# Layers: where the two halves of the value products of a tile stand in TensorE's order

## The chip, the cores and the metric

The kernel runs on one core of a Trainium2 chip. The metric is the device time of one execution in microseconds (us), from three runs of the kernel before; less is better.

## The reference

`x` has 8 sequences of 1024 rows and 256 columns, float32. Two blocks follow each other, each closed by a residual and a layer norm:

```python
x = _layernorm(x + attention(x, Wq, bq, Wk, bk, Wv, bv, Wo))   # 16 heads of 16, softmax over all 1024 keys
x = _layernorm(x + layers(x, ...))                             # DEPTH = 2 of the layer below
```

A layer of the second block, cut to what matters here (8 heads of 64, windows of 128 rows, each with the window before it):

```python
q, k, v = split(shift_token(x) @ wqkv)
q, k = rotary_xpos(l2norm(q) * qs, l2norm(k) * ksc)
sim = einsum('bhwid,bhwjd->bhwij', q * 8, look_around(k))      # own window and the one before
attn = softmax(where(mask, -max, sim))
o = einsum('bhwij,bhwjd->bhwid', attn, look_around(v))         # the value products
x = x + o @ wo
h = layernorm(shift_token(x)) * lg + lb
a, g = split(h @ w1 + b1)
x = x + (a * gelu(g)) @ w2 + b2
```

## The kernel before

The program has two passes. `attention_pass` makes the first block; the change does not touch it. `layers_pass` makes both layers of the second block in one stream of tiles: a tile is 128 rows (one window), `TILES` = 64 tiles a layer, `ALL` = 128 tiles in all. Eight of them make a sequence, and the first tile of each sequence (t = 0) has no window before it, so it has half the keys.

Every engine walks through one list of steps, made by `plan_layers`, and does the part of each step that is its own. The order in that list is written by hand: for each turn `s` of the loop it adds some 30 steps of several neighbouring tiles (`s - 3` is three tiles behind the one being loaded). So the place of a step in the list sets the order on each engine's queue, and the waits on semaphores do the rest. `phase` is `s % 4`; the MLP works on groups of four tiles, and its steps stand in certain phases only. One of the four `mlp_out` steps of a group (`mlp_out`, `s - 11`) stands in turns of phase 3, near the start of the turn.

The steps that matter here, for a tile n:

- `window_scores`, parts 0 and 1: the scores of heads 0 to 3 and 4 to 7, written to the two `pair_banks` of PSUM (L1060). VectorE adds the mask and takes the maximum of each head (L1259, four operations a part); PE may write a bank again once `max_done` says that its heads are done. `mlp_in` and `mlp_out` use the same two banks in turn.
- `exp`, parts 0 to 3: ScalarE's exponentials of two heads each (L1183).
- `invert` and `spread`: VectorE inverts the sums and widens them (`inv_wide`); PE transposes that in four pieces into `turn_bank` (L1075), and ScalarE copies it to `inv_rows` (L1189).
- `p_transpose`, parts 0 to 3: PE transposes two heads of probabilities into `turn_bank` (L1069), ScalarE copies them to `probs_t` (L1176).
- `attend`, parts 0 and 1: the value products of heads 0 to 3 and of heads 4 to 7, from `probs_t` and `v` into `attend_bank` (L1086). Each matmul writes 64 partitions. In the trace a part is 16 matmul records, 8 where t = 0.
- `o_split`: VectorE multiplies the attended values by `inv_rows` (L1274) once both parts are done.

All four `TURN_USES` (`turn_q`, `turn_k`, `p_transpose`, `spread`) share the single bank `turn_bank`, so PE's next use waits until ScalarE has copied the one before:

```python
if s.kind in TURN_USES and s.use:
    pe.wait_ge(turn_taken, s.use)
```

Of the kernel before, what the change touches and what calls it, by code (L numbers as in the profile page):

```python
# [651 lines left out]
def plan_layers():  # L652

    steps = []

    def add(kind, n, part=0):
        if (TILES if kind in ("load_x1", "finish_mean") else 0) <= n < ALL:
            steps.append(Step(kind, n=n, part=part))

    for k in range(STAGES):  # L660
        steps.append(Step("w_load", n=k))
    for s in range(-2, ALL + 14):
        phase = s % MGRP
        add("ln_apply", s - 5)
        add("window_scores", s - 2, 0)
        add("squares", s - 1)
        add("spread", s - 3)
        add("exp", s - 2, 0)
        add("exp", s - 2, 1)
        add("attend", s - 3, 0)  # L670
        if phase == 3:
            add("mlp_out", s - 11)
        add("p_transpose", s - 3, 3)
        add("rope_sin", s - 1)
        add("window_scores", s - 2, 1)
        if phase == 3:
            add("finish_mean", s - 11)
        add("ln_transpose", s - 5)
        add("load", s + 2)
        add("bias", s - 8)  # L680
        add("project_v", s - 2)
        add("attend", s - 3, 1)
        if phase == 0:
            add("finish", s - 11)
        add("exp", s - 2, 2)
        add("p_transpose", s - 2, 0)
        add("o_split", s - 3)
        add("rope_cos", s - 1)
        add("o_rest", s - 3)
        if phase == 1:  # L690
            add("load_x1", s - 9)
        if phase == 0:
            add("mlp_in", s - 8, 0)
        if phase == 1:
            add("finish", s - 10)
        if phase == 3:
            add("mlp_out", s - 10)
        if phase == 2:
            add("mlp_in", s - 10, 4)
        if phase == 3:  # L700
            add("finish_mean", s - 10)
        if phase == 3:
            add("mlp_out", s - 9)
        if phase == 1:
            add("mlp_in", s - 9, 2)
        add("p_transpose", s - 2, 1)
        add("h_transpose", s)
        if phase == 3:
            add("mlp_out", s - 8)
        add("wo", s - 3)  # L710
        if phase == 3:
            add("load_x1", s - 10)
        if phase == 1:
            add("mlp_in", s - 9, 3)
        if phase == 2:
            add("mlp_in", s - 10, 5)
        if phase == 0:
            add("mlp_in", s - 8, 1)
        add("y_stats", s - 4)
        add("turn_q", s - 1)  # L720
        add("exp", s - 2, 3)
        if phase == 3:
            add("load_x1", s - 8)
        add("project_k", s)
        add("turn_k", s - 1)
        add("project_q", s)
        if phase == 0:
            add("load_x1", s - 6)
        if phase == 0:
            add("finish", s - 12)  # L730
        add("p_transpose", s - 2, 2)
        if phase == 3:
            add("finish_mean", s - 8)
        if phase == 0:
            add("finish", s - 10)
        if phase == 3:
            add("finish_mean", s - 9)
        add("invert", s - 2)
        add("y_shift", s - 3)
        for k, at in enumerate(W_SPLIT_AT):  # L740
            if at == s:
                steps.append(Step("w_split", n=k))
                if k + STAGES < len(W_ORDER):
                    steps.append(Step("w_load", n=k + STAGES))
    return steps
# [49 lines left out]
def layers_pass(nc, both, x1_src, x2_scratch, out):  # L795


    with ExitStack() as ctx:
# [110 lines left out]

        def tiles():  # L910
            steps = plan_layers()
            counts, made, used, pair_uses, pair_of = {}, {}, {}, [], {}

# [584 lines left out]
```

## Time and profile before

| | |
|---|---|
| median of 3 runs | 4438.82 us (4437.38 to 4440.46) |
| the profiled execution's own time | 4440.72 us |
| its span, first to last instruction | 4438.9 us |
| mean granted clock of TensorE | 0.982 |
| PE busy | 4231.1 us (95%) |
| DVE busy | 3510.5 us (79%) |
| ACT busy | 3091.3 us (70%) |
| POOL busy | 2222.5 us (50%) |
| first and last spread copy of the layers (L1189) | 1842.4 and 4371.6 us |

PE is TensorE's matmuls, PEld its weight loads, DVE VectorE, ACT ScalarE, POOL GpSimd. Times are us after the first instruction. A row of the timeline gives start, duration, engine, line, operation, what it writes and reads and how many instructions were merged; in brackets stands the idle time of the engine before it and what ended it. A matmul's record includes its way through the array, so the end of one overlaps the start of the next: the pace is read from start to start.

### The profile page before, as it was taken

Reading aid. Unit: us, or ns where it says so; the run is one execution under the profiler, and the core shown is the slowest. Engines: PE = TensorE matmul, PEld = TensorE weight load, DVE = VectorE, ACT = ScalarE, POOL = GpSimd, SP = SyncE. Lnnn points to the kernel's source line nnn. Section 1 sums busy time; section 2 is a strip of 40 time slices with the busy share of each in tenths; the row PEclk is TensorE's granted clock in tenths of the full one; section 3 lists DMA queues with packets and bytes.
Section 4 is the critical chain, followed back from the end, with each engine's and each line's share of the span. In section 5 each row is a group of like instructions: output and inputs, shape, how many; then the busy total and the mean of one; then the engine's idle time right before and its main releaser. Section 6 shows DMA issues by size and latency. Waiting matters only on the chain.

```text
span 4438.9 us, 90701 instructions
## 1 busy us (share of the span) xinstructions
PE 4231.1 (95%) x28864; PEld 2596.5 (58%) x28864; DVE 3510.5 (79%) x8101; ACT 3091.3 (70%) x6997; POOL 2222.5 (50%) x3208
## 2 busy tenths in 40 slices
PE   5999999999999999699999999999999999999997
PEld 2223232323233222478788788887778878788886
DVE  3898989898888895477777777777788888888886
ACT  1687777777777787366767767677677676776764
POOL 6545454545545440355545555454455555555552
PEclk7899999999999999799999999999999999999999
DMA  2000000000000000110000000001111010110100
GB/s 83 11 11 20 11 21 11 23 9 23 9 24 17 6 16 13 50 30 28 21 27 22 24 28 22 25 24 35 33 38 31 28 33 28 34 32 28 33 23 27
DMA packets 133218, 112.49 MB, mean 25 GB/s; under 512 B 22344, under 2 KB 130716, under 8 KB 132764
## 3 DMA queue, kind: packets, MB, share of 16 engines
q1 hardware_dynamic: 128428, 106.15, 7.8%
q8 instruction: 254, 4.16, 0.4%
q14 instruction: 200, 1.64, 0.1%
q10 hardware_dynamic: 4336, 0.54, 0.1%
HBM read 70.46 MB, written 27.26 MB: 22 GB/s over the span
## 4 chain that ended last, share of the span: by engine, by line
PE 55%; DVE 2%; POOL 1%; ACT 1%; issue 1%; DMA 0%; SPq 0%; POOLq 0%; DVEq 0%; ACTq 0%
PE l_psum L906 11%; PE l_psum L907 11%; PE l_psum L908 11%; PE l_psum L1060 6%; PE l_psum L1086 5%; PE l_psum L1069 5%; PE l_psum L1048 3%; PE l_psum L1075 2%; PE l_psum L1101 1%; PE l_psum L1027 1%; DVE l_probs L1259 0%; POOL l_work_a L1369 0%; DVE l_x_out L1326 0%; POOL l_rot L1372 0%; DVE l_w L1223 0%
## 5 line engine op out<-in xcount | busy, mean ns | idle before, releaser
L477 DVE TENSOR_REDUCE a_row_max<-a_psum 128x1 f32<-128x512 f32 x2048 | 1304.8, 682 | 94.4 <-PE a_psum L363 80.1
L431 ACT ACTIVATE a_probs<-a_psum 128x512 f32<-128x512 f32 x2048 | 1131.8, 606 | 350.3 <-PE a_psum L379 347.3
L363 PE MATMUL a_psum<-a_stacks 48*128 48x512 f16 x2048 | 682.9, 387 | 8.6 <-DVE a_row_max L477 7.1
L379 PE MATMUL a_psum<-a_stacks 50*128 50x512 f16 x2048 | 650.5, 382 | 17.6 <-ACT a_probs L431 14.8
L386 PE MATMUL a_psum<-a_probs,a_v_ones 128*17 128x512 f32 x4096 | 539.0, 598 | 0.0
L379 PEld LDWEIGHTS a_psum<-a_stacks 50*128 50x128 f16 x2048 | 151.6, 93 | 643.3 <-issue 542.3
L1183 ACT ACTIVATE l_probs<-l_probs,l_neg_max 128x256 f32<-128x256 f32 (+1 forms) x1024 | 496.7, 490 | 11.0 <-DVE l_neg_max L1259 11.0
L1369 POOL TENSOR_TENSOR l_work_a<-l_work_a,l_work_b 128x512 f32<-128x512 f32 x256 | 394.6, 1541 | 185.5 <-DVE l_work_a L1249 183.7
L1176 ACT COPY l_probs_t<-l_psum 128x512 f32<-128x512 f32 (+1 forms) x512 | 284.7, 556 | 291.1 <-PE l_psum L1069 285.4
L1259 DVE CUSTOM_DVE_ANT_0 l_probs<-l_psum,b_mask 128x256 f32<-128x256 f32 (+1 forms) x1024 | 355.0, 403 | 123.8 <-PE l_psum L1060 122.5
L1361 POOL TENSOR_TENSOR l_inv_norm<-l_clipped,b_exponent 128x16 f32<-128x16 f32 x128 | 375.4, 2933 | 10.7
L906 PE MATMUL l_psum<-b_wqkv,l_h_t 128*128 128x512 f32 x768 | 336.6, 438 | 1.1 <-DVE l_h_t L1230 1.1
L1358 POOL TENSOR_SCALAR l_clipped<-l_squares_sum 128x16 f32<-128x16 f32 x128 | 33.3, 260 | 587.6 <-DVE l_squares_sum L1233 587.6
L1069 PE MATMUL l_psum<-b_ident,l_probs 128*128 128x128 f32 x1920 | 306.5, 279 | 10.2 <-ACT l_probs_t L1176 5.2
L906 PE MATMUL l_psum<-l_ln_t,l_w 128*114 128x512 f32 (+1 forms) x768 | 311.4, 405 | 2.9 <-DVE l_ln_t L1306 2.3
L1372 POOL TENSOR_TENSOR l_rot<-l_work_a,l_inv_norm 128x512 f32<-128x512 f32 x256 | 301.7, 1179 | 20.1
L907 PE MATMUL l_psum<-b_wqkv,l_h_t 128*128 128x512 f32 x768 | 305.9, 398 | 0.0
L908 PE MATMUL l_psum<-b_wqkv,l_h_t 128*128 128x512 f32 x768 | 305.0, 397 | 0.0
L907 PE MATMUL l_psum<-l_ln_t,l_w 128*114 128x512 f32 (+1 forms) x768 | 302.9, 394 | 0.0
L908 PE MATMUL l_psum<-l_ln_t,l_w 128*114 128x512 f32 (+1 forms) x768 | 302.6, 394 | 0.0
L1060 PE MATMUL l_psum<-l_k_t,l_q_t 64*128 64x256 f32 (+1 forms) x2048 | 278.9, 390 | 18.6 <-DVE l_neg_max L1259 10.3
L1313 DVE SCALAR_TENSOR_TENSOR l_hid_full<-l_psum,b_b_a,l_gate 114x512 f32<-114x512 f32 x192 | 144.2, 751 | 188.3 <-ACT l_gate L1210 105.6
(146 smaller groups left out, 9809.9 us busy)
## 6 DMA issues: line engine op xcount, KB each, us to landing
l_x<-x_scratch SPq DMA_DIRECT2D x128, 128.0 KB, 4.7
l_rope<-rope_scratch SPq DMA_DIRECT2D x128, 128.0 KB, 4.1
a_x_in<-x SPq DMA_DIRECT2D x8, 1024.0 KB, 5.4
a_x_res<-x SPq DMA_DIRECT2D x8, 1024.0 KB, 5.4
x_scratch<-a_x_out SPq DMA_DIRECT2D x64, 128.0 KB, 1.7
x_scratch<-l_x_out SPq DMA_DIRECT2D x64, 128.0 KB, 3.9
l_x_in<-x_scratch SPq DMA_DIRECT2D x64, 128.0 KB, 4.4
out<-l_x_out SPq DMA_DIRECT2D x64, 128.0 KB, 1.7
```

The lines of the kernel that those rows point to most:

```text
L363: pe.matmul(max_banks[s.n % 3], stacks[rows, s.slot, 0, pair, s.t * P:(s.t + 1) * P], stacks[rows, s.slot, 1, pair, s.part * HALF:(s.part ...
L379: pe.matmul(score_banks[s.n % 3], k_rows, q, start=True, stop=True).then_inc(scores_ready, 1)
L386: ins = pe.matmul(value_bank[32 * j:32 * j + VW, :], v_ones[:, s.par, t, s.g * GRP + j, :], probs[:, GRP * (s.n % 2) + ORDER.index(j), :], ...
L431: act.activation(probs[:, s.n % (2 * GRP)], score_banks[s.n % 3], ACT.Exp, scale=float(INV_SCALE)).then_inc(probs_ready, 1)
L477: dve.tensor_reduce(row_max[:, s.part, s.j, s.t:s.t + 1], max_banks[s.n % 3], AX.X, ALU.max, negate=True)\
L906: eng.matmul(out, left[0], right[0], start=first, stop=False)
L907: eng.matmul(out, left[0], right[1], start=False, stop=False)
L908: return eng.matmul(out, left[1], right[0], start=False, stop=final)
L1060: ins = pe.matmul(out.rearrange("p (w k) -> p w k", w=keys), q_t[rows, chunk, :], k_t[rows, chunk, 0:keys, :], start=True, stop=True)
L1069: ins = pe.transpose(turn_bank[:, at:at + P], probs[:, 2 * s.part + h, w * P:(w + 1) * P], ident[:])
L1183: act.activation(probs[:, head, keys], probs[:, head, keys], ACT.Exp, scale=-1.0, bias=neg_max[:, n % 2, head:head + 1], accum_out=sums[:, ...
L1369: pool.tensor_tensor(work_a[:, w], work_a[:, w], work_b[:, w], ALU.add).then_inc(rope_added, 1)
```

## The change

`attend` part 0 of tile `s - 3` leaves its place between `spread` and `p_transpose` part 3 and stands directly ahead of `attend` part 1, after `window_scores` part 1, `ln_transpose` and `project_v`.

```diff
@@ -667,7 +667,6 @@
         add("spread", s - 3)
         add("exp", s - 2, 0)
         add("exp", s - 2, 1)
-        add("attend", s - 3, 0)
         if phase == 3:
             add("mlp_out", s - 11)
         add("p_transpose", s - 3, 3)
@@ -679,6 +678,7 @@
         add("load", s + 2)
         add("bias", s - 8)
         add("project_v", s - 2)
+        add("attend", s - 3, 0)
         add("attend", s - 3, 1)
         if phase == 0:
             add("finish", s - 11)
```

TensorE's queue, layers, a turn without `mlp_out` near its start; before (`l_inv_wide` is the spread, `l_probs` a `p_transpose`, `l_k_t,l_q_t` the scores, `l_probs_t,l_v` the value products; `waits` names the semaphores):

```order
L1060 MATMUL l_psum<-l_k_t,l_q_t 128x256 x3
L1075 MATMUL l_psum<-b_ident,l_inv_wide 128x128 [waits l_inv_spread,l_turn_taken]
L1075 MATMUL l_psum<-b_ident,l_inv_wide 128x128 x3
L1086 MATMUL l_psum<-l_probs_t,l_v 64x128 [waits l_o_scaled,l_turn_taken]
L1086 MATMUL l_psum<-l_probs_t,l_v 64x128 x7
L1069 MATMUL l_psum<-b_ident,l_probs 128x128 [waits l_exp_done,l_turn_taken]
L1069 MATMUL l_psum<-b_ident,l_probs 128x128 x3
L1060 MATMUL l_psum<-l_k_t,l_q_t 128x256 [waits l_max_done,l_turn_taken]
L1060 MATMUL l_psum<-l_k_t,l_q_t 128x256 x3
L1101 MATMUL l_psum<-b_ident,l_normed 128x128 [waits l_y_normed,l_small_taken]
```

And the same place of TensorE's queue with the change:

```order
L1060 MATMUL l_psum<-l_k_t,l_q_t 128x256 x3
L1075 MATMUL l_psum<-b_ident,l_inv_wide 128x128 [waits l_inv_spread,l_turn_taken]
L1075 MATMUL l_psum<-b_ident,l_inv_wide 128x128 x3
L1069 MATMUL l_psum<-b_ident,l_probs 128x128 [waits l_exp_done,l_turn_taken]
L1069 MATMUL l_psum<-b_ident,l_probs 128x128 x3
L1060 MATMUL l_psum<-l_k_t,l_q_t 128x256 [waits l_max_done,l_turn_taken]
L1060 MATMUL l_psum<-l_k_t,l_q_t 128x256 x3
L1101 MATMUL l_psum<-b_ident,l_normed 128x128 [waits l_y_normed,l_small_taken]
```

The two uses of `turn_bank`, L1075 and L1069, now stand next to each other. Further on in the same turn, TensorE's queue with the change, after `project_v`:

```order
L908 MATMUL l_psum<-b_wqkv,l_h_t 128x512
L1086 MATMUL l_psum<-l_probs_t,l_v 64x128 [waits l_o_scaled,l_turn_taken]
L1086 MATMUL l_psum<-l_probs_t,l_v 64x128 x7
L1086 MATMUL l_psum<-l_probs_t,l_v 64x128 [waits l_turn_taken]
L1086 MATMUL l_psum<-l_probs_t,l_v 64x128 x7
L1069 MATMUL l_psum<-b_ident,l_probs 128x128 [waits l_exp_done,l_turn_taken]
```

There stood one group of eight before, and now there are two. In a turn with `mlp_out` near its start (here t = 0), TensorE's queue with the change:

```order
L1075 MATMUL l_psum<-b_ident,l_inv_wide 128x128 [waits l_inv_spread,l_turn_taken]
L1075 MATMUL l_psum<-b_ident,l_inv_wide 128x128 x3
L906 MATMUL l_psum<-l_w_0,l_hid 128x256 [waits l_hid_lo,l_stage_lo,l_max_done]
L907 MATMUL l_psum<-l_w_1,l_hid 128x256
L908 MATMUL l_psum<-l_w_0,l_hid 128x256
```

Here `mlp_out` follows the spread directly, and its first matmul waits for `max_done` of the scores of part 0. The queues of VectorE, ScalarE, GpSimd and SyncE have the same rows before and after.

## Rows read from the trace of the kernel before

**Rows 1.** The page, busy time of each engine.

```profile
PE 4231.1 (95%) x28864; PEld 2596.5 (58%) x28864; DVE 3510.5 (79%) x8101; ACT 3091.3 (70%) x6997; POOL 2222.5 (50%) x3208
```

**Rows 2.** Windows of the layers: length, PE, PEld, DVE, ACT, POOL busy, clock, DMA.

```profile
1841.00:1950.00 109.00, 92.35 (x666) 69.40 (x664) 71.95 (x207) 72.72 (x189) 55.57 (x47) 1.00 0.15 42
1950.00:3044.00 1094.00, 1089.88 (x7874) 883.88 (x7874) 809.78 (x2170) 768.67 (x1897) 558.42 (x495) 1.00 0.08 24
...
3275.00:4333.00 1058.00, 1053.89 (x7620) 855.06 (x7616) 866.26 (x2313) 740.65 (x1826) 591.55 (x589) 1.00 0.10 30
```

**Rows 3.** Waits of PE in the layers (from 1838 us): total us, times, longest.

```profile
PE l_psum L1060 <- DVE l_neg_max L1259: 9.2, 11, 1.4
PE l_psum L1060 <- DVE l_x_out L1326: 8.2, 30, 0.4
...
PE l_psum L1069 <- ACT l_inv_rows L1189: 4.0, 8, 1.3
```

**Rows 4.** Timeline of an ordinary tile, from its spread to the second scores.

```profile
3002.57 0.65 PE L1075 MATMUL l_psum<-b_ident,l_inv_wide 128*128 128x128 f32 x4
...
3003.16 1.09 PE L1086 MATMUL l_psum<-l_probs_t,l_v 128*64 128x128 f32 x16
3003.26 0.59 ACT L1189 COPY l_inv_rows<-l_psum 128x512 f32<-128x512 f32 x1
...
3004.06 0.08 DVE L1259 DVE_READ_ACCUMULATOR2_ANT l_neg_max<- 128x1 f32 x1
...
3004.18 0.66 PE L1069 MATMUL l_psum<-b_ident,l_probs 128*128 128x128 f32 x4
...
3004.77 1.14 PE L1060 MATMUL l_psum<-l_k_t,l_q_t 64*128 64x256 f32 x8
```

**Rows 5.** Timeline of PE, the second visit of the value products, same tile.

```profile
3007.59 1.09 PE L1086 MATMUL l_psum<-l_probs_t,l_v 128*64 128x128 f32 x16
3008.61 0.66 PE L1069 MATMUL l_psum<-b_ident,l_probs 128*128 128x128 f32 x4
3009.02 0.48 PE L906 MATMUL l_psum<-l_ln_t,l_w 128*114 128x512 f32 x1
```

**Rows 6.** Timeline of a tile with mlp_out between value products and p_transpose.

```profile
3021.96 0.66 PE L1075 MATMUL l_psum<-b_ident,l_inv_wide 128*128 128x128 f32 x4
...
3022.76 0.08 DVE L1259 DVE_READ_ACCUMULATOR2_ANT l_neg_max<- 128x1 f32 x1
...
3023.57 0.38 PE L906 MATMUL l_psum<-l_w,l_hid 114*128 114x256 f32 x1
...
3025.73 0.60 PE L1069 MATMUL l_psum<-b_ident,l_probs 128*128 128x128 f32 x4
3025.93 0.42 DVE L1326 TENSOR_TENSOR l_x_out<-l_psum,l_y 128x256 f32<-128x256 f32 x1 [1.27 <-PE l_psum L908]
...
3026.50 1.13 PE L1060 MATMUL l_psum<-l_k_t,l_q_t 64*128 64x256 f32 x8 [0.17 <-DVE l_x_out L1326]
```

**Rows 7.** Timeline of PE, such a tile with t = 0.

```profile
2942.67 0.66 PE L1086 MATMUL l_psum<-l_probs_t,l_v 128*64 128x128 f32 x8
2943.26 0.39 PE L906 MATMUL l_psum<-l_w,l_hid 114*128 114x256 f32 x1
...
2946.20 1.14 PE L1060 MATMUL l_psum<-l_k_t,l_q_t 64*128 64x256 f32 x8 [0.39 <-DVE l_x_out L1326]
```

**Rows 8.** Timeline of an early tile, where PE waits for both ACT and DVE.

```profile
1877.44 0.59 ACT L1189 COPY l_inv_rows<-l_psum 128x512 f32<-128x512 f32 x1
...
1878.08 0.66 PE L1069 MATMUL l_psum<-b_ident,l_probs 128*128 128x128 f32 x4 [0.25 <-ACT l_inv_rows L1189]
...
1879.57 0.08 DVE L1259 DVE_READ_ACCUMULATOR2_ANT l_neg_max<- 128x1 f32 x1
...
1879.80 1.14 PE L1060 MATMUL l_psum<-l_k_t,l_q_t 64*128 64x256 f32 x8 [1.06 <-DVE l_neg_max L1259]
```

**Rows 9.** The spread copies of all tiles: count, duration ns min/median/max, first and last.

```profile
L1189 ACT COPY l_inv_rows<-l_psum x128: 585/586/592, 1842.4 to 4371.6; 128x512 f32<-128x512 f32 x128
```

## The prediction

> **What bounds the kernel now.** I read the page first: PE is busy 95% of the span, DVE 79%, ACT 70%, POOL 50% [rows 1]. The change lies in the layers only, so I asked for windows of that stage. In its two long steady stretches PE is busy 1089.88 of 1094 us and 1053.89 of 1058 us, DVE at most 866 of 1058 [rows 2]: PE is the bound there, and whatever its queue gains or loses is gained or lost by the kernel. The view of waits says the same: in 128 tiles PE waits 8 times for the spread copy (L1189), 4.0 us in all, 11 times for the maxima, 9.2 us, and 30 times for `l_x_out`, 8.2 us [rows 3]. Those 30 are the turns with `mlp_out` near the start (s = 11, 15, ..., 127). Then I read one tile of each kind in order of time.
>
> **The change part by part.** No instruction is added or removed, and the queues of the other four engines keep their order, so all of it is PE's own time and PE's waits. All times below count from the start of the tile's spread (L1075).
>
> *The place that part 0 leaves, in an ordinary tile.* Before: spread at 0, value products at 3003.16 - 3002.57 = 0.59, `p_transpose` at 1.61, second scores at 2.20 [rows 4]. The value products hide something there that PE's rows alone do not show: `p_transpose` must wait until ACT has copied the spread out of the one `turn_bank`. That copy starts at 0.69, right behind the last transpose, and ends at 3003.85, that is at 1.28 [rows 4]. The value products cover it, and now the cover is gone. Where PE does wait for this copy today, it starts 0.05 after the copy's end (1878.03 to 1878.08) [rows 8]. So `p_transpose` starts at 1.28 + 0.05 = 1.33; PE stands still from about 0.65 on, the end of the spread's records. From `p_transpose` to the scores it is 0.59 as before (4.18 to 4.77) [rows 4]: the scores start at 1.92, 0.28 sooner than before. Is their bank free by then? The last maximum of part 0 ends at 3004.14, that is at 1.57 [rows 4], and a waiting PE starts 0.15 later (1879.65 to 1879.80) [rows 8]: at 1.72. That is 0.20 ahead of 1.92, so this wait does not bind.
>
> *The place that part 0 goes to.* A visit of 16 records takes 1.02 from start to start (3007.59 to 3008.61) [rows 5], one of 8 takes 0.59 (2942.67 to 2943.26) [rows 7]. So 8 records cost 0.43 and what is left, 0.16, is paid once a visit. Sixteen more records in an open visit cost 2 x 0.43 = 0.86.
>
> *An ordinary tile:* 0.86 - 0.28 = +0.58 us.
>
> *What of PE's own time is saved* is inside these numbers. Four transposes ahead of value products take 0.59 [rows 4], ahead of a full-width matmul 0.41 (3008.61 to 3009.02) [rows 5]: 0.18 on the way in, and the 0.16 on the way out. Together 0.34 us a tile are no longer spent on going into and out of the 64-column form. Against them stands the stop: `p_transpose` could follow the spread at 0.41 and starts at 1.33, 0.92 later. 0.92 - 0.34 = 0.58, the same number by another way.
> The Trainium skill, TensorEngine Tiling (Array Packing), section Key Properties, says that changing the tiling mode drains TensorE, which a change of tile within a mode does not. The trace agrees with it by the 0.18 and 0.16 above. By this rule alone the change would be a gain; that is the first rival below.
>
> *A tile with `mlp_out` near the start* (30 of them). Before: `mlp_out` at 1.61, `p_transpose` at 3.77, scores at 4.54 [rows 6]. Now `mlp_out` follows the spread; by PE alone it could start at 0.41. But it writes the first of the pair banks, whose second maximum ends at 3022.84, at 0.88 [rows 6]; with the 0.15 it starts at 1.03, so here the stop is smaller. From there it is 2.16 to `p_transpose` (3023.57 to 3025.73) and 0.77 more to the scores, which wait for `l_x_out` as they do today [rows 6]: 1.03 + 2.16 + 0.77 = 3.96, 0.58 sooner. The spread copy (1.28) is long done. Net 0.86 - 0.58 = +0.28. Where t = 0, `mlp_out` starts at 0.59 + 0.59 = 1.18 before [rows 7], so 0.15 sooner, and only 8 records are moved: 0.43 - 0.15 = +0.28 as well. 30 x 0.28 = 8.4 us.
>
> *Tiles in which the second scores wait for the maxima today:* 11 times [rows 3], at the start of each layer, while weights are split. There `p_transpose` can come earlier or later, the scores start with the last maximum as before, and nothing is given back: +0.86 each, 9.5 us. Behind the value products stands `o_split` on DVE and then the chain over POOL to `turn_q`, all of it released by the end of the value products, so I take it that these tiles pass the delay on.
>
> *Ordinary tiles:* the copy runs 128 times, with 585 to 592 ns each time [rows 9], so there are 128 tiles; less 30 and 11 are 87. 87 x 0.58 = 50.5 us.
>
> What is late next? `o_split` starts 0.58 later against the start of the tile; but what PE needs of it (`wo`, `turn_q`, `turn_k`) keeps its distance in PE's queue from the value products, so no new wait follows. The steps that come sooner (`ln_transpose`, `project_v`) only gain slack.
>
> Sum: 50.5 + 9.5 + 8.4 = **+68.4 us**. The profiled execution took 4440.7 us, so it would take 4509; it lies 1.9 us above the median of the three runs, 4438.8, against which I predict 4438.8 + 68.4 = **4507 us**, 1.5% slower.
>
> **Bounds.** Not shown before is a `p_transpose` that starts on an empty array and is followed at once by scores. From below: it takes 0.41, as ahead of a full-width matmul, and not 0.59; then an ordinary tile costs 0.40, and the sum is 53, so 4492. From above: nothing is given back, because the scores then wait for a maximum that comes later than 1.72; then 98 tiles cost 0.86, and the sum is 84 + 8 = 93, so 4532. I take 0.59, which the same two steps show in the same order.
>
> **The rivals.**
> - *Faster: two changes of form saved and the copy hidden.* If PE had other work or the copy were released early, 128 x 0.34 = 44 us would be gained: 4395 us. It decides where the copy ends: at 0.36 after the spread's start nothing is lost (0.36 + 0.05 = 0.41), and the gain is gone when it ends later than 0.36 + 0.34 = 0.70. For it speak the 0.18 and 0.16. Against it the copy's end at 1.28, whose 0.59 alone are too long, and a queue that has nothing else between the two steps. 5%.
> - *No change: PE's queue absorbs it.* If another engine set the pace, the later value products would be hidden: 4439 us, within 0.2%. Against it are 4 us of idle PE in 1094 [rows 2]. 3%.
> - *The full price in all tiles:* the scores wait in each tile, 4532 us, as worked out above. It needs the maxima 0.20 later than today, and DVE keeps its order. 8%.
> - *The clock.* If the new stops cost TensorE its granted clock for part of the layers, the time would rise by far more: each 1% of some 2500 us at 1.2 instead of 2.4 GHz adds 25 us; at 4% it is 4607. But in 1841 to 1950 us PE idles 16.65 of 109 us and is granted 1.00 throughout [rows 2], and the new stops are 0.7 us in some 19. 4%.
>
> **How the numbers follow.** My forecast has the remaining 80%. The range, 4484 to 4536, takes in both bounds (4492 and 4532) with a few us for waits that move, and so the full price; outside stay the two cases that are not slower (8%), the clock (4%) and some 6% for what I have not seen. What a measurement can tell from no change is about 0.2%, 9 us. Slower by more than that: 80 + 8 + 4 = 92%; same 3%; faster 5%.
>
> **What would show it.** In the profile after: waits of L1069 for ACT `l_inv_rows` in nearly every tile without `mlp_out`, each about 0.7 long; the second scores 1.92 after the spread; 30 waits of `mlp_out`'s L906 for `l_neg_max`, starts at 1.03; one visit of 32 value products that takes 1.88 from start to start; PE's busy share of the steady stretches down by about three points; the clock unchanged. It is wrong if the scores start at 2.20 or later (full price), if L1069 starts before 1.28, or if the tile-to-tile period of ordinary tiles grows by less than 0.4 us.

## The result, and the profile after

The change is slower: 4525.56 us median (4513.77 to 4530.82, 4 runs) against 4438.97 us; the ratio is 1.0195, with a 95% interval of 1.0182 to 1.0209. Forecast were 4507 us and a range from 4484 to 4536: +68.4 us, where the medians show +86.6. The profiled execution took 4521.18 us, its span is 4519.4 us.

The page of the kernel after, busy time of each engine:

```profile
PE 4230.9 (94%) x28864; PEld 2609.4 (58%) x28864; DVE 3504.6 (78%) x8101; ACT 3086.4 (68%) x6997; POOL 2223.8 (49%) x3208
```

PE does the same work in the same busy time as in [rows 1]; the span grew by 80.5 us around it. The waits of PE in the layers of the kernel after (total us, times, longest):

```profile
PE l_psum L1069 <- ACT l_inv_rows L1189: 74.8, 98, 2.3
PE l_psum L906 <- DVE l_neg_max L1259: 14.9, 30, 2.3
PE l_psum L1060 <- DVE l_neg_max L1259: 9.4, 11, 1.4
PE l_psum L1060 <- DVE l_x_out L1326: 8.2, 30, 0.4
```

Against [rows 3], two lines are new in substance. `p_transpose` waits for the spread copy in 98 tiles where it was 8, and `mlp_out` waits for the maxima 30 times where it was twice, by this line of the kernel before:

```profile
PE l_psum L906 <- DVE l_neg_max L1259: 3.0, 2, 1.7
```

The other two did not move. In two steady windows of the kernel after (length, busy times, clock) PE is busy 97% where it was over 99% in [rows 2]:

```profile
1950.00:3044.00 1094.00, 1057.06 (x7651) 860.60 (x7650) 787.40 (x2127) 749.92 (x1858) 543.71 (x482) 1.00 0.08 24
...
3370.00:4420.00 1050.00, 1015.41 (x7374) 828.09 (x7374) 836.43 (x2237) 716.47 (x1776) 569.89 (x566) 1.00 0.10 29
```

The timeline of the kernel after, an ordinary tile (start, duration, engine, line), to be read beside [rows 4] and [rows 5]:

```profile
2852.20 0.66 PE L1075 MATMUL l_psum<-b_ident,l_inv_wide 128*128 128x128 f32 x4
...
2852.89 0.59 ACT L1189 COPY l_inv_rows<-l_psum 128x512 f32<-128x512 f32 x1
...
2853.53 0.66 PE L1069 MATMUL l_psum<-b_ident,l_probs 128*128 128x128 f32 x4 [0.68 <-ACT l_inv_rows L1189]
2853.69 0.08 DVE L1259 DVE_READ_ACCUMULATOR2_ANT l_neg_max<- 128x1 f32 x1
...
2854.12 0.70 PE L1060 MATMUL l_psum<-l_k_t,l_q_t 64*128 64x256 f32 x4
...
2856.94 1.97 PE L1086 MATMUL l_psum<-l_probs_t,l_v 128*64 128x128 f32 x32
2858.84 0.66 PE L1069 MATMUL l_psum<-b_ident,l_probs 128*128 128x128 f32 x4
```

From the spread's start: the copy ends at 1.28, `p_transpose` starts at 1.33, the scores at 1.92; the one visit of 32 records lasts 1.90. And a tile with `mlp_out`, to be read beside [rows 6]:

```profile
2728.73 0.66 PE L1075 MATMUL l_psum<-b_ident,l_inv_wide 128*128 128x128 f32 x4
...
2729.76 0.36 PE L906 MATMUL l_psum<-l_w,l_hid 114*128 114x256 f32 x1 [0.37 <-DVE l_neg_max L1259]
...
2731.95 0.60 PE L1069 MATMUL l_psum<-b_ident,l_probs 128*128 128x128 f32 x4
...
2732.72 0.49 PE L1060 MATMUL l_psum<-l_k_t,l_q_t 64*128 64x256 f32 x2 [0.17 <-DVE l_x_out L1326]
```

`mlp_out` starts at 1.03, the scores at 3.99.

**Where the 80.5 us are.** I took the period of each tile, from the start of its spread to the start of the next, in both traces. Ordinary tiles have +0.59 (+0.65 one in eight, where the next tile is a t = 0; the last two, 125 and 126, have -0.34 and -0.05). The 127 differences add up to 83.2 us: 49.5 in 85 ordinary tiles, 11.0 in the 30 with `mlp_out` (0.15 to 0.71 each), and 22.7 in 12 tiles around the start of a layer. These are tiles 0 to 5, 61, 63, 67, 69 and 70, the 11 in which the second scores wait for the maxima, and tile 71. The first spread starts 4.45 us sooner, which is from the part of the kernel that was not changed, and the end after the last spread is 1.7 us longer: 83.2 - 4.45 + 1.7 = 80.5. The change run again (after_again, below) gives 83.5 for the 127 tiles and the same differences tile by tile, to 0.16. The medians of the first comparison lie 6 us further apart than its two profiled executions, and no trace shows where.

The 12 tiles are where the forecast is off: 22.7 us for some 10 (11 x 0.86 and, for tile 71, 0.58). Tiles 63 and 67 alone have +3.8 each, 0, 2, 3, 61 and 70 have +1.7 to +2.5. The windows that hold tiles 63 and 67 show why; the kernel before, then the kernel after:

```profile
3085.00:3110.00 25.00, 21.94 (x157) 16.90 (x157) 18.78 (x52) 18.00 (x43) 11.14 (x11) 1.00 0.12 35
3170.00:3195.00 25.00, 22.39 (x165) 17.44 (x163) 19.40 (x53) 19.15 (x44) 10.28 (x9) 1.00 0.13 34
```

```profile
3122.00:3147.00 25.00, 22.63 (x141) 17.95 (x141) 16.22 (x44) 15.46 (x39) 11.13 (x11) 0.86 0.12 34
3212.00:3237.00 25.00, 22.65 (x138) 17.63 (x140) 16.38 (x41) 16.45 (x38) 10.31 (x9) 0.86 0.11 32
```

The granted clock is 1.00 before and 0.86 after: part of these stretches ran at 1.2 GHz in place of 2.4. Tile 67 in PE's rows of the kernel after:

```profile
3212.92 0.66 PE L1075 MATMUL l_psum<-b_ident,l_inv_wide 128*128 128x128 f32 x4
3214.86 0.66 PE L1069 MATMUL l_psum<-b_ident,l_probs 128*128 128x128 f32 x4 [1.28 <-ACT l_inv_rows L1189]
3216.59 2.08 PE L1060 MATMUL l_psum<-l_k_t,l_q_t 64*128 64x256 f32 x8 [1.07 <-DVE l_neg_max L1259]
```

PE stands still twice in a row, for 1.28 and 1.07 us, and then the scores take 2.08 where they take 1.14 at full clock [rows 4]. In the kernel before the same two waits of this tile are 0.25 and 1.07, and the scores take 1.14.

### The profile page after: what moved, and what is told of

The parts are those of the page before. It is cut to its first block, busy times and chain, and to the rows that moved or that the text cites. A ratio compares the mean times of both kernels' runs of the same rounds, so it can differ in the third digit from the quotient of the medians.

```text
span 4519.4 us, 90701 instructions
## 1 busy us (share of the span) xinstructions
PE 4230.9 (94%) x28864; PEld 2609.4 (58%) x28864; DVE 3504.6 (78%) x8101; ACT 3086.4 (68%) x6997; POOL 2223.8 (49%) x3208
## 4 chain that ended last, share of the span: by engine, by line
PE 54%; ACT 2%; DVE 2%; issue 1%; POOL 1%; DMA 0%; SPq 0%; ACTq 0%; POOLq 0%; DVEq 0%
PE l_psum L906 11%; PE l_psum L907 11%; PE l_psum L908 11%; PE l_psum L1060 5%; PE l_psum L1069 5%; PE l_psum L1086 5%; PE l_psum L1048 2%; ACT l_inv_rows L1189 1%; PE l_psum L1101 1%; PE l_psum L1075 1%; DVE l_probs L1259 1%; PE l_psum L1027 1%; POOL l_work_a L1369 0%; ACT l_work_a L1163 0%; DVE l_x_out L1326 0%
## 5 line engine op out<-in xcount | busy, mean ns | idle before, releaser
L1069 PE MATMUL l_psum<-b_ident,l_probs 128*128 128x128 f32 x1920 | 306.0, 279 | 80.5 <-ACT l_inv_rows L1189 74.8
L1069 PEld LDWEIGHTS l_psum<-b_ident,l_probs 128*128 128x128 f32 x1920 | 220.1, 140 | 158.0 <-ACT l_inv_rows L1189 98.1
```

The source lines that it names most:

```text
L1069: ins = pe.transpose(turn_bank[:, at:at + P], probs[:, 2 * s.part + h, w * P:(w + 1) * P], ident[:])
```

## The experiments

**The change with the spread in a bank of its own** (own_bank), and the same with the order of before (own_bank_before). Is it the shared bank that makes the stop?

```diff
-SMALL_USES = ("h_transpose", "ln_transpose")
+SMALL_USES = ("h_transpose", "ln_transpose", "spread")
-TURN_USES = ("turn_q", "turn_k", "p_transpose", "spread")
+TURN_USES = ("turn_q", "turn_k", "p_transpose")
...
-ins = pe.transpose(turn_bank[:, k * P:(k + 1) * P], inv_wide[:, k * P:(k + 1) * P], ident[:])
-ins.then_inc(turn_filled, 1)
+ins = pe.transpose(small_bank[:, k * P:(k + 1) * P], inv_wide[:, k * P:(k + 1) * P], ident[:])
+ins.then_inc(small_filled, 1)
...
```

> The change as it is, but the spread's transposes go to the small bank and no longer share turn_bank with p_transpose, so p_transpose need not wait for the spread copy. My theory: the stop for the copy is gone, and the next wait stands behind it: the second scores cannot start before the last maximum, 1.72 us after the spread. An ordinary tile is then 1.72 - 2.20 + 0.86 = +0.38 us against before, the 30 tiles with mlp_out +0.28, 11 tiles +0.86: 4439 + 33 + 8 + 10 = 4490 us, and L1069 waits for l_inv_rows nowhere. Rival 'one wait only' (the copy is all there is): the two form changes saved show in full, about 4400 us. Rival 'the later place costs, not the wait' (the value products delay o_split and what follows): no gain over the change, 4515 to 4525 us.

> Control: the order of before, with the spread in the small bank. PE waits for the spread copy only 8 times there, 4.0 us in all. Every theory: within 5 us of 4439 us.

Measured: 4496.08 us, ratio 1.0125 (1.0107 to 1.0143), and for the control 4437.87 us, 0.9995 (0.9986 to 1.0005). The timeline of own_bank, an ordinary tile:

```profile
2840.78 0.66 PE L1075 MATMUL l_psum<-b_ident,l_inv_wide 128*128 128x128 f32 x4
...
2841.27 0.60 PE L1069 MATMUL l_psum<-b_ident,l_probs 128*128 128x128 f32 x4
2841.47 0.59 ACT L1189 COPY l_inv_rows<-l_psum 128x512 f32<-128x512 f32 x1
...
2842.27 0.08 DVE L1259 DVE_READ_ACCUMULATOR2_ANT l_neg_max<- 128x1 f32 x1
...
2842.50 0.70 PE L1060 MATMUL l_psum<-l_k_t,l_q_t 64*128 64x256 f32 x4 [0.62 <-DVE l_neg_max L1259]
```

`p_transpose` now starts at 0.49, before the copy begins, so the bank was the cause of its stop. PE stands one step later instead: the scores wait for the last maximum and start at 1.72. It is 55 us slower than the kernel before, where the change was 83 to 87 slower, so only some 30 us come back. "One wait only" is out: the value products covered two waits. The total of 4490 came out by errors that cancel: the terms of 33, 8 and 10 us measured 24.2 (ordinary tiles, where those ahead of a t = 0 have -0.15 in place of +0.38), 9.7 and 20.2. The last are the early tiles again, and the granted clock is 0.86 around tile 67 here too.

**The same stop with two visits** (stop_two): part 0 stands behind `p_transpose`, with no other change to the order of before.

```diff
-        add("attend", s - 3, 0)
         if phase == 3:
             add("mlp_out", s - 11)
         add("p_transpose", s - 3, 3)
+        add("attend", s - 3, 0)
```

> Order of before, but part 0 of the value products stands behind p_transpose part 3 and not ahead of it: two visits remain, the stop after the spread is there. My theory: p_transpose at 1.33, value products at 1.92, scores at 2.95 in place of 2.20: +0.75 us in 87 tiles, 0 in the 11 where the maxima end last, +0.26 in 30: 4439 + 65 + 8 = 4512 us. Rival 'the later place of the value products costs, not the stop': the place is hardly later, so about 4440 us.

Measured: 4510.21 us, ratio 1.0156 (1.0137 to 1.0176). Ordinary periods are +0.75 to +0.81, the scores start at 2.94. The place of the value products is hardly later than before, and yet most of the loss is there: what costs is that they no longer stand between the spread and `p_transpose`. Its waits of PE for the spread copy are those of the change:

```profile
PE l_psum L1069 <- ACT l_inv_rows L1189: 74.8, 98, 2.3
```

In the 12 early tiles, though, it costs 0.8 us in all where the change costs 22.7. Tile 67 has the stop of 1.28 us as in the change, but 16 records of value products behind it in place of the wait for the maxima, and its window keeps the full clock (a dip falls in tile 68 instead, with +2.2):

```profile
3207.00:3232.00 25.00, 21.36 (x150) 16.56 (x147) 19.20 (x51) 19.13 (x44) 10.28 (x9) 1.00 0.13 33
```

**The change with another cover** (cover_v, timed twice): `project_v` stands where part 0 stood.

```diff
         add("exp", s - 2, 1)
+        add("project_v", s - 2)
         if phase == 3:
             add("mlp_out", s - 11)
...
-        add("project_v", s - 2)
         add("attend", s - 3, 0)
         add("attend", s - 3, 1)
```

> The change, and project_v (1.48 us of PE) moved between the spread and mlp_out or p_transpose, so that both the spread copy (ends 1.28 us after the spread) and the maxima (1.72 us) are covered. My theory: no stop is left, and the two form changes saved (0.34 us a tile) are the whole difference: 4439 - 128 x 0.34 = 4395 us, range 4388 to 4410; scores of part 1 start 2.48 us after the spread. Rival 'the later place costs': 4500 us or more. Rival 'form changes cost nothing where the queue is full': 4439 us.

> The version with project_v as cover once more: 4397 to 4404 us, 0.8 to 0.95% under the kernel before.

Measured: 4402.89 us, ratio 0.9912 (0.9894 to 0.9930), then 4403.20 us, 0.9913 (0.9899 to 0.9926). This version beats both kernels. The timeline of cover_v, PE and the copy of an ordinary tile:

```profile
2809.15 0.66 PE L1075 MATMUL l_psum<-b_ident,l_inv_wide 128*128 128x128 f32 x4
...
2809.56 0.48 PE L906 MATMUL l_psum<-b_wqkv,l_h_t 128*128 128x512 f32 x1
...
2809.84 0.59 ACT L1189 COPY l_inv_rows<-l_psum 128x512 f32<-128x512 f32 x1
...
2811.04 0.60 PE L1069 MATMUL l_psum<-b_ident,l_probs 128*128 128x128 f32 x4
2811.57 1.13 PE L1060 MATMUL l_psum<-l_k_t,l_q_t 64*128 64x256 f32 x8
2812.63 0.44 PE L1101 MATMUL l_psum<-b_ident,l_normed 128*128 128x128 f32 x2
...
2813.00 1.97 PE L1086 MATMUL l_psum<-l_probs_t,l_v 128*64 128x128 f32 x32
```

No row of PE has a wait. The scores start at 2.42, past both the copy (1.28) and the maxima (1.57), and ordinary periods are 0.27 to 0.30 shorter than before, those with `mlp_out` 0.31 to 0.43 (28 of the 30; tiles 64 and 68 have 2.3 and 0.7, the last two ordinary ones 1.2 and 0.9). The 12 early tiles gain 1.7 us in all, as most of them still wait for the maxima. So 38 us came of the 44 that a full 0.34 in all 128 tiles would be.

**`project_v` moved alone** (v_early_two), value products in two visits:

```diff
         add("attend", s - 3, 0)
+        add("project_v", s - 2)
         if phase == 3:
             add("mlp_out", s - 11)
...
-        add("project_v", s - 2)
         add("attend", s - 3, 1)
```

> Order of before, with project_v alone moved ahead of mlp_out and p_transpose part 3: value products still in two visits. It takes the one-visit part out of cover_v. My theory: nothing is saved and no wait is new, 4439 within 8 us; so cover_v's gain of 38 us is the one visit. Rival 'it is project_v's place that gains': about 4400 us.

Measured: 4463.65 us, ratio 1.0062 (1.0044 to 1.0080): slower, which none of the theories had. The waits of PE in its layers:

```profile
PE l_psum L906 <- DVE l_ln_t L1306: 21.6, 30, 2.3
...
PE l_psum L1086 <- ACT l_probs_t L1176: 7.7, 11, 1.0
```

With `project_v` gone from between `ln_transpose` and `mlp_in`, too little is left on PE to cover DVE's work on `l_ln_t`, and 30 times `mlp_in` waits; the value products, too, wait 11 times for their probabilities. Before, these two waits came once each, 2.3 and 0.5 us. So "no wait is new" was wrong for this kernel. In cover_v the same gap holds 32 records of value products and the wait for `l_ln_t` is there once, as before. In the 43 ordinary tiles whose period is +0.06 here, cover_v has -0.30 (29 tiles) or -0.27 (14). One visit in place of two is worth 0.36 or 0.33 there, for the 0.34 of the prediction. The total time of v_early_two does not show this, and the place of `project_v` by itself gains nothing.

**The change in turns of phase 3 alone** (mlp_only):

```diff
-        add("attend", s - 3, 0)
+        if phase != 3:
+            add("attend", s - 3, 0)
...
+        if phase == 3:
+            add("attend", s - 3, 0)
         add("attend", s - 3, 1)
```

> The change in the turns of phase 3 alone (the 30 with mlp_out near the start, and tiles 0 and 4). My theory, with the net costs that the trace of the change shows in such tiles (0.27 to 0.43): 30 x 0.35 + 1.3 = +12 us, 4451 us; the prediction's 0.28 gives 4448. Rival 'mlp_out covers the copy, so the one visit gains 0.34 there': 4429 us.

Measured: 4449.66 us against 4436.01 us, ratio 1.0029 (1.0019 to 1.0038), +13.7 us: 11.2 in the 30 tiles, the rest in tiles 0 and 4. Even with an `mlp_out` behind the spread the cover was worth more than the visit, since `mlp_out` waits for the maxima (30 times, 14.9 us, as in the change). The rival of 4429 is out.

**The stop filled with work** (fill, fill3), and the change once more (after_again). Do the 13 us in the early tiles come from the clock? The filler stands behind the spread of every tile whose number is not a multiple of four; it writes `attend_bank`, so it first waits until `o_split` of the tile before is done:

```diff
 ins = pe.transpose(turn_bank[:, k * P:(k + 1) * P], inv_wide[:, k * P:(k + 1) * P], ident[:])
 ins.then_inc(turn_filled, 1)
+after(pe, o_scaled, "o_split", n - 1)
+for k in range(7 if n % MGRP else 0):
+    pe.matmul(attend_bank[:, k % OC * P:(k % OC + 1) * P], mask[:, 0, 0:P], ident[:],
+              start=True, stop=True)
```

> The change, with seven matmuls of constants (128x128, result overwritten) put on PE behind each spread outside the mlp_out tiles: about 0.76 us of work from 0.41 on, inside the stop that ends at 1.33. Theory 'the stops lose clock': the parts of the change's time that the steps do not explain, some 12 us in tiles 0 to 3, 61, 63, 67 and 70, where stretches at 1.2 GHz fell, come from PE being idle; with the stop filled they shrink, and the time is 4505 to 4515 us, periods of ordinary tiles unchanged at +0.59. Rival 'the clock falls for the other waits of these tiles' (for maxima, rot, weights): no difference to the change, 4518 to 4528 us. Rival 'PE's work in the stop is not free': each us of it shows, 4525 + 98 x 0.7 = 4590 us.

> The change itself once more, beside the others on the same chip: 4514 to 4531 us as before, more spread than the kernel before has, with the slower runs at the lower mean clock.

Measured: 4571.21 us for fill, ratio 1.0301 (1.0284 to 1.0318), and 4518.87 us for the change, 1.0187 (1.0171 to 1.0202). I had sized the filler wrongly: seven matmuls are 14 records and last 1.56 us, not 0.76, so they outlast the stop and ordinary tiles have 0.61 to 0.69 more than in the change. And yet, with more work in them, the tiles in question are shorter than in the change: tiles 2 and 3 by 1.6, 63 and 67 by 2.9 each, 70 by 1.6, 61 by 1.25. So fill was run again with three matmuls (`range(3 if n % MGRP else 0)`):

> As the filled stop before, but with three matmuls in place of seven: at the 0.11 us a record measured there, six records run from 0.49 to about 1.16, within the stop that ends at 1.33. Theory 'the stops lose clock': periods of ordinary tiles are those of the change (+0.59), tiles 2, 3, 63, 67 and 70 are 1.5 to 2.9 us shorter than in the change, and the time is 4505 to 4512 us. Rival 'it took seven, the clock falls for the waits for maxima': 4516 to 4526 us as the change.

Measured: 4510.56 us, ratio 1.0163 (1.0149 to 1.0177). Ordinary periods are those of the change to 0.02 (but for the last two). Tiles 2, 3, 61, 63, 67 and 70 are 1.3 to 2.9 shorter, while 4 and 69 are 1.6 longer. So a dip of the clock still falls here and there: tile 4 gets no filler, but tile 69 does, and why it falls there is not shown. Tile 0, which gets no filler either, has +1.7 as in the change. The windows of fill3 that hold its tiles 63 (from 3117.1 us) and 67 (from 3201.7 us):

```profile
3115.00:3140.00 25.00, 21.72 (x155) 17.08 (x153) 18.01 (x48) 17.76 (x42) 11.16 (x11) 1.00 0.12 34
3200.00:3225.00 25.00, 22.35 (x157) 17.51 (x155) 17.41 (x43) 18.56 (x41) 10.62 (x10) 1.00 0.12 33
```

The clock is granted in full in both. The periods of the 127 tiles add up to 7.6 us less than in the change. The steps of the kernel start no sooner in ordinary tiles for work that computes nothing, so what it gives back is clock. It shows in the tiles more surely than in the time as a whole, as the intervals of the two ratios, 1.0163 and 1.0187, overlap.

## Why the prediction was right, and where it was not

- *PE is the bound, and its queue absorbs nothing.* Right: the delays of the 127 periods add up to the growth of the span, and "no change" is out.
- *The ordinary tile.* Forecast +0.58, measured +0.59, by the steps as put: `p_transpose` at 1.33, scores at 1.92. The visit of 32 records takes 1.90, not 1.88. This term was 50.5 us for 87 tiles and measured 49.5 in 85. In its second working one number was 0.08 off: `p_transpose` can follow the spread at 0.49 (own_bank), not at 0.41. The stop is then 0.84 and the way into the 64-column form 0.10, and 0.84 - 0.26 is again 0.58.
- *The bank of the scores is free by 1.72.* Right, and own_bank shows the very number.
- *The tiles with `mlp_out`.* `mlp_out` starts at 1.03 as forecast; it runs 0.03 longer to `p_transpose`, and in half of these tiles a later run of MLP matmuls takes 0.11 more, which I can't explain. 11.0 us for 8.4.
- *The tiles that wait for the maxima* are the term that was mis-sized. That they pass on 0.86 each was right where the clock held: tiles 1, 5 and 69 have 0.83 to 0.87, tile 4 has 0.73. (Tile 71, not one of the 11, has 0.87 too.) But the prediction kept the clock as a rival for the whole of the layers, with "the clock unchanged" in the forecast, and argued from a window in which PE idled 15% at full clock. What it missed is that in these very tiles the new stop comes on top of an older wait. Seven of them lost clock: they have 18.5 us where 7 x 0.86 = 6.0 were forecast, 12.5 of the 13 us.
- *What is shown of the clock, and what is not.* For six of the seven tiles fill and fill3 show that the idle time cost the clock, and stop_two shows that the same stop with work behind it does not cost it there; for tile 0 it is not shown, as no filler stood there. The waits alone do not tell in which tile a dip falls: tile 69 has 1.27 and 1.06 us of waits in the change, nearly those of tile 67, and kept its clock. The four times of the change follow their mean clocks (4513.77 us at 0.983, 4530.82 at 0.977), but so do those of the kernel before, and a mean does not say where the clock was lost.
- *The rule of the pages* (the Trainium skill, TensorEngine Tiling (Array Packing), Key Properties: a change of tiling mode drains the array): the runs agree, with 0.33 to 0.36 us a tile for one visit saved. By itself it would have forecast a gain, and the change lost, since what was saved on going in and out is less than the stop that the visit had covered.

The rival "two changes of form saved and the copy hidden" named the gain nearly rightly, 38 us for 44, but only half of its condition. With the copy out of the way alone (own_bank) the kernel was still 1.25% slower; with the copy and the maxima covered (cover_v) it came to 4403 us for the 4395 forecast.

## What to carry to other kernels

A group of instructions that seems to cost two mode changes may be what keeps an in-order queue fed: before it is moved, look at which semaphores the instruction behind it waits for, and when each is released, and fill the hole with another step that is ready. Remove one such wait and the next may stand close behind it (here 0.4 us); so list all of them. Where TensorE already waits, a further short stop can cost clock on top of its length: in tiles 63 and 67 some 2.9 us beside the 0.86 that the steps explain.

## What the runs showed of the hardware

- A 128 x 128 matmul of float32 in full-width form takes 0.11 us a record (14 in 1.56 in fill, at full clock), the value products in 64-column form 0.054 us a record (8 in 0.43); both have 128 columns of moving data and two records a matmul. I had taken the second for the first.
- A copy on ACT lets PE go 0.05 us after its end (2853.48 to 2853.53 in the kernel after), a maximum on DVE 0.15 us after its end (2842.35 to 2842.50 in own_bank), and so in the other tiles read here.
- Three useless matmuls in the stop, in three tiles of four, made the 127 periods 7.6 us shorter in all, by the clock alone; the windows of tiles 63 and 67 are granted 1.00 in place of 0.86.
- One wait of 1.28 us with work behind it kept the full clock (stop_two, tile 67); 1.28 and 1.07 us with only a `p_transpose` between them did not (the kernel after, tile 67), though nearly the same pair did in tile 69.
